# Reordering the start, the last two turns and the tail of a fused attention and sparse feed-forward kernel

**Profile.** The page is one execution under the profiler, slowest core; times in us unless marked ns, Lnnn a source line. Parts: engine busy times, 40 slices in busy tenths (PEclk is TensorE's granted clock), DMA queues, the critical chain, the costliest instruction groups (busy, mean ns, idle before and its releaser), DMA issues.

```text
span 407.6 us, 6626 instructions
## 1 busy us (share of the span) xinstructions
PE 397.9 (98%) x2499; PEld 351.7 (86%) x2499; DVE 325.3 (80%) x568; ACT 195.4 (48%) x403; POOL 143.3 (35%) x197
## 2 busy tenths in 40 slices
PE   8989999999999999999999999999999999999994
PEld 5968888899888988989888898989988898878893
DVE  4964799968978687867979679796887868969896
ACT  4655356422845156360673408542383515634542
POOL 2338204041642336241470426405164233620015
PEclk9999999999999999999999999999999999999998
DMA  4982032600045000730009000360005100010003
GB/s 126 353 243 75 2 103 40 191 2 2 2 115 170 2 0 2 185 100 1 2 11 248 26 2 0 68 167 2 0 2 125 56 2 1 2 51 0 2 0 103
DMA packets 19377, 26.31 MB, mean 65 GB/s; under 512 B 1801, under 2 KB 14994, under 8 KB 19346
## 3 DMA queue, kind: packets, MB, share of 16 engines
q1 hardware_dynamic: 19058, 25.77, 22.4%
q10 hardware_dynamic: 288, 0.13, 0.1%
HBM read 12.52 MB, written 4.20 MB: 41 GB/s over the span
## 4 chain that ended last, share of the span: by engine, by line
PE 87%; DVE 5%; DMA 2%; ACT 2%; POOL 2%; issue 1%; SPq 1%; POOLq 0%; DVEq 0%; ACTq 0%
PE ps_g L1081 8%; PE ps_g L1083 7%; PE ps_g L1082 7%; PE ps_u L1081 7%; PE ps_u L1083 7%; PE ps_u L1082 7%; PE ps_y L1233 6%; PE ps_y L1235 6%; PE ps_y L1234 6%; PE ps_a L1148 4%; PE ps_a L1082 3%; PE ps_a L1083 3%; PE ps_a L1081 3%; PE ps_a L1165 2%; PE ps_a L1166 2%; PE ps_a L1087 2%
## 5 line engine op out<-in xcount | busy, mean ns | idle before, releaser
L481 ACT ACTIVATE sil_all<-ps_g 128x512 f32<-128x512 f32 x64 | 37.9, 593 | 110.6 <-PE ps_g L1083 110.5
L788 DVE TENSOR_TENSOR h_all<-sil_all,ps_u 128x512 f32<-128x512 f32 x64 | 43.7, 683 | 32.2 <-PE ps_u L1083 27.9
L1233 PE MATMUL ps_y<-wd_h,hs_h 128*128 128x256 f32 x224 | 64.5, 288 | 0.1
L1235 PE MATMUL ps_y<-wd_h,hs_l 128*128 128x256 f32 x224 | 62.5, 279 | 0.0
L1234 PE MATMUL ps_y<-wd_l,hs_h 128*128 128x256 f32 x224 | 62.4, 279 | 0.0
L487 ACT ACTIVATE habs<-h_all 128x512 f32<-128x512 f32 x64 | 40.1, 627 | 31.6 <-DVE h_all L788 28.3
L1081 PE MATMUL ps_g<-x1T_h,wgu_h 128*128 128x512 f32 x128 | 51.7, 404 | 0.0
L1081 PE MATMUL ps_u<-x1T_h,wgu_h 128*128 128x512 f32 x128 | 51.5, 402 | 0.0
L1082 PE MATMUL ps_g<-x1T_l,wgu_h 128*128 128x512 f32 x128 | 50.5, 395 | 0.0
L1083 PE MATMUL ps_g<-x1T_h,wgu_l 128*128 128x512 f32 x128 | 50.5, 395 | 0.0
L1083 PE MATMUL ps_u<-x1T_h,wgu_l 128*128 128x512 f32 x128 | 50.5, 395 | 0.0
(11 more groups left out here) (243 smaller groups left out, 987.3 us busy)
## 6 DMA issues: line engine op xcount, KB each, us to landing
xT_in<-in_x_t SPq DMA_DIRECT2D x16, 256.0 KB, 4.8
xin<-in_x SPq DMA_DIRECT2D x8, 512.0 KB, 5.3
qdup<-qk SPq DMA_DIRECT2D x14, 256.0 KB, 3.5
kst<-k SPq DMA_DIRECT2D x28, 128.0 KB, 2.8
out_y<-x SPq DMA_DIRECT2D x7, 512.0 KB, 3.6
h_all<-in_w_gu SPq DMA_DIRECT2D x4, 512.0 KB, 7.3
kst<-qk SPq DMA_DIRECT2D x14, 128.0 KB, 3.8
x<-in_w_down SPq DMA_DIRECT2D x1, 512.0 KB, 9.8
```

What stands on the lines that cost most here:

```text
L481: act.activation(sil[m % 2], ps_g[m % 2][:], ACT.Silu).then_inc(sil_ready, 1)
L788: dve.tensor_tensor(h[g][:, m], sil[m % 2], ps_u[m % 2][:], ALU.mult).then_inc(h_ready, 1)
L1233: pe.matmul(dst, hs_h[g][:, m, cols], wd_h[:, g, j], start=opens, stop=False, skip_group_check=True)
L1235: mm = pe.matmul(dst, hs_l[g][:, m, cols], wd_h[:, g, j], start=False, stop=closes, skip_group_check=True)
```

**Old kernel.**

| What | us |
|---|---|
| Median of 3 runs | 409.46 |
| Lowest and highest | 409.18, 410.49 |
| The profiled execution's own time | 409.73 |
| Its span | 407.6 |
| PE busy | 397.9 (98%) |
| PEld busy | 351.7 (86%) |
| DVE busy | 325.3 (80%) |
| ACT busy | 195.4 (48%) |
| POOL busy | 143.3 (35%) |

**Computes.**

```python
def _L0_attn_ref(x, Wq, Wk, Wv, Wo, Wg, decay_logits, out_scale):
    q = x @ Wq
    gate = softmax(x @ Wg)
    diff = pos[None, :] - pos[:, None]
    causal = (diff > 0)
    expn = maximum(diff - 1, 0)
    blended = 0
    for i in range(3):
        k, v = x @ Wk[i], x @ Wv[i]
        w = sigmoid(decay_logits[i]) ** expn * causal
        scores = einsum('btd,bsd->bts', q, k) * w[None]
        blended += gate[..., i:i + 1] * einsum('bts,bsd->btd', scores, v)
    return blended @ Wo * out_scale

def _L0_ffn_ref(x, w_gate, w_up, w_down):
    h = silu(x @ w_gate) * (x @ w_up)
    h_sparse = the two of every four neighbours with the largest |h|, the others 0
    return h_sparse @ w_down

x = layernorm(x + _L0_attn_ref(x, ...))      # x: 16 x 256 x 256, D = 64, eps 1e-5
x = layernorm(x + _L0_ffn_ref(x, ...))       # hidden width 1024
```

**Patch.** It changes orders and a few operands, and none of the matrix work. In the opening, two of ten warm-up matmuls go, the transpose of the decay powers moves behind the first two projection products, some low parts change places, `wo_h` is cast ahead of the gate weights, and chunk 0's first norm runs ahead of part of chunk 1's query and key evacuation on both ScalarE and VectorE. The addition of epsilon in that norm and in the tail moves from GpSimd to VectorE. In turn 6 (`turn_more` is false) the squares of chunk 7 come ahead of the last silu. In the last turn and the tail, selects, casts, silu and norms change places on ScalarE and VectorE. `norm1` gets a parameter for its tiles; no call passes it.

```diff
             def first_stats():
-                pool.wait_ge(ssq1_done, NT)
+                pool.wait_ge(moment_step, 1)
                 pool.nop(nofuse=True)
-                pool.tensor_scalar(rstd1[:], meanvar[:, :, 1], EPS, None, ALU.add).then_inc(rstd1_step, 1)
-                pool.wait_ge(rstd1_step, 1)
-                pool.tensor_tensor(rstd1[:], rstd1[:], mhalf[:], ALU.pow).then_inc(rstd1_step, 1)
+                pool.tensor_tensor(rstd1[:], ssq1[:], mhalf[:], ALU.pow).then_inc(rstd1_step, 2)
                 pool.wait_ge(rstd1_step, 2)
-                pool.wait_ge(moment_step, 1)
+                pool.wait_ge(moment_step, 2)
                 pool.tensor_tensor(shift1[:], nmean1[:], rstd1[:], ALU.mult).then_inc(first_shift, 1)
...
 
-            def norm1(n):
+            def norm1(n, tiles=POOL_TILES):
                 pool.wait_ge(shift1_ready, n)
...
                 pool.nop(nofuse=True)
-                for t in POOL_TILES:
+                for t in tiles:
                     pool.tensor_scalar(x1[n % 3][:, t], xin[n % 2][:, t], rstd1[:, t:t + 1], shift1[:, t:t + 1],
...
             norm2(CHUNKS - 2, POOL_TILES)
-            for step, tiles in enumerate((slice(0, 2), slice(2, 3), slice(3, 4))):
-                pool.wait_ge(end_mean, tiles.stop)
+            for tiles in (slice(0, 2), slice(2, 3), slice(3, 4)):
+                pool.wait_ge(end_var_ready, tiles.stop)
                 pool.nop(nofuse=True)
-                pool.tensor_scalar(end_rstd[:, tiles], meanvar[:, tiles, 1], EPS, None, ALU.add).then_inc(end_step, 1)
-                pool.wait_ge(end_step, 2 * step + 1)
-                pool.tensor_tensor(end_rstd[:, tiles], end_rstd[:, tiles], mhalf[:, tiles], ALU.pow).then_inc(end_step, 1)
+                pool.tensor_tensor(end_rstd[:, tiles], end_var[:, tiles], mhalf[:, tiles], ALU.pow).then_inc(end_step, 1)
 
...
 
-            def norm1(n):
+            def norm1(n, tiles=ACT_TILES):
                 if n >= 3:
                     act.wait_ge(y_stored[n % 3], n // 3 * 16)
-                normalise(n - 1, xin[n % 2], rstd1, shift1, shift1_ready, x1[n % 3], x1_ready, ACT_TILES)
+                normalise(n - 1, xin[n % 2], rstd1, shift1, shift1_ready, x1[n % 3], x1_ready, tiles)
 
...
                     xT_high(n + 1)
-                silu(c, 1, 3)
-                magnitude(c, 1, 2)
-                squares1(n)
+                    silu(c, 1, 3)
+                    magnitude(c, 1, 2)
+                    squares1(n)
+                else:
+                    squares1(n)
+                    silu(c, 1, 3)
+                    magnitude(c, 1, 2)
                 magnitude(c, 1, 3)
...
                 magnitude(c, 0, 0)
+                hs_high(p, 1, 0)
                 silu(c, 0, 1)
-                hs_high(p, 1, 0)
+                hs_high(p, 1, 1)
                 magnitude(c, 0, 1)
                 silu(c, 0, 2)
-                hs_high(p, 1, 1)
                 magnitude(c, 0, 2)
...
                 magnitude(c, 1, 1)
-                silu(c, 1, 3)
                 magnitude(c, 1, 2)
                 hs_high(c, 0, 0)
+                silu(c, 1, 3)
+                hs_high(c, 0, 1)
                 magnitude(c, 1, 3)
-                hs_high(c, 0, 1)
                 act.wait_ge(y_done, c * PAIRS)
...
             act.activation(early[:], zeros[:, 0:8], ACT.Silu).then_inc(early_done, 1)
-            gate_up_high(0, 0)
             act.wait_ge(scaled_wo, 1)
             high(wo_h[:], wo_s, whi_wo)
+            gate_up_high(0, 0)
             gate_up_high(0, 1)
...
             qk_high(1, 0, ps_g)
-            qk_high(1, 1, ps_g)
             first_norm(0)
             first_norm(1)
+            qk_high(1, 1, ps_g)
             x1T_high(0)
...
                 dve.wait_ge(ssq1_done, NT)
+                dve.tensor_scalar(ssq1[:], meanvar[:, :, 1], EPS, None, ALU.add).then_inc(moment_step, 1)
                 dve.tensor_scalar(nmean1[:], meanvar[:, :, 0], -1.0, None, ALU.mult).then_inc(moment_step, 1)
...
                 dve.wait_ge(rstd1_step, 2)
-                dve.wait_ge(moment_step, 1)
+                dve.wait_ge(moment_step, 2)
                 for t in tiles:
...
                 dve.bn_aggr(meanvar[:, t], moments[:, t]).then_inc(end_mean, 1)
+                dve.wait_ge(end_mean, t + 1)
+                dve.tensor_scalar(end_var[:, t:t + 1], meanvar[:, t, 1:2], EPS, None, ALU.add).then_inc(end_var_ready, 1)
 
...
                 dve.wait_ge(end_mean, t + 1)
-                dve.wait_ge(end_step, 2 * max(t, 1))
+                dve.wait_ge(end_step, max(t, 1))
                 dve.tensor_scalar(x1[c % 3][:, t], ends[t][:, 0:V], meanvar[:, t, 0:1], end_rstd[:, t:t + 1],
...
                 p = c - 1
+                select(p, 1, 0)
                 times_up(c, 0, 0)
-                select(p, 1, 0)
+                select(p, 1, 1)
                 times_up(c, 0, 1)
-                select(p, 1, 1)
                 hs_low(p, 1, 0)
+                hs_low(p, 1, 1)
                 times_up(c, 0, 2)
-                hs_low(p, 1, 1)
                 one_pair(c, 0, 0, 0)
...
                 select(c, 0, 0)
+                select(c, 0, 1)
                 times_up(c, 1, 3)
-                select(c, 0, 1)
                 for k in range(2):
...
                 end_moment(c, 1)
+                end_norm(c, 0)
+                end_norm(c, 1)
                 end_moment(c, 2)
-                end_norm(c, 0)
                 end_moment(c, 3)
-                end_norm(c, 1)
                 end_norm(c, 2)
...
             qk_weights_low(0)
+            xT_low(0, (0,))
             dve.wait_ge(powers_turned, 1)
             dve.tensor_copy(power_rows[:], ps_a[0][0:NK * (NG + 1), 0:P]).then_inc(power_rows_ready, 1)
-            xT_low(0, (0,))
             qk_weights_low(1)
...
             dve.reciprocal(zsum[:], zsum[:]).then_inc(gate_step, 1)
-            xT_low(1, (0,))
             gate(0, 0)
             first_blend(0)
-            xT_low(1, (1,))
+            xT_low(1, (0,))
             gate(0, 1, ps_a[0])
...
             bl_low(0)
+            xT_low(1, (1,))
             low_gate_up(0, 1, 0)
...
             first_mean()
+            first_norm((2, 3))
             qk_low(1, 0, ps_g)
-            first_norm((2, 3))
             qk_low(1, 1, ps_g)
...
                     pe.matmul(bank[:], wqk_h[:, 0, cols], xT_h[:, 0], start=True, stop=False)
+                pe.wait_ge(ident_step, 2)
+                pe.wait_ge(dpow_ready, 1)
+                pe.transpose(ps_a[0][0:NK * (NG + 1), 0:P], dpow[:].rearrange("p k j -> p (k j)"),
+                             ident[:]).then_inc(powers_turned, 1)
                 pe.wait_ge(wlo_qk, 1)
...
                     pe.matmul(bank[:], wqk_l[:, 0, cols], xT_h[:, 0], start=False, stop=False)
+                pe.wait_ge(xT_lo, 1)
+                for bank, cols in both_banks:
+                    pe.matmul(bank[:], wqk_h[:, 0, cols], xT_l[:, 0], start=False, stop=False)
                 pe.wait_ge(whi_qk, 2)
...
                     pe.matmul(bank[:], wqk_h[:, 1, cols], xT_h[:, 1], start=False, stop=False)
-                pe.wait_ge(xT_lo, 1)
-                for bank, cols in both_banks:
-                    pe.matmul(bank[:], wqk_h[:, 0, cols], xT_l[:, 0], start=False, stop=False)
                 for bank, cols in both_banks:
...
             pe.wait_ge(still_set, 1)
-            keep_awake(10, ps_y[0])
-            pe.wait_ge(ident_step, 2)
-            pe.wait_ge(dpow_ready, 1)
-            pe.transpose(ps_a[0][0:NK * (NG + 1), 0:P], dpow[:].rearrange("p k j -> p (k j)"),
-                         ident[:]).then_inc(powers_turned, 1)
+            keep_awake(8, ps_y[0])
             first_qk()
...
             turn_blend(0)
-            pe.wait_ge(xT_lo, 2 * KT)
+            pe.wait_ge(xT_lo, KT + 1)
             qk_part(1, ps_g[0], 0, 0)
...
             project(0, ps_u, False)
+            pe.wait_ge(xT_lo, 2 * KT)
             qk_part(1, ps_g[0], 0, 1)
```

More of the change, by code:

```diff
@@ L126, in seq_postln_kernel @@
         meanvar = sb("meanvar", [P, NT, 2], F32)
-        end_rstd = sb("end_rstd", [P, NT], F32)
+        end_rstd, end_var = sb("end_rstd", [P, NT], F32), sb("end_var", [P, NT], F32)
         early = sb("early", [NK, 8], F32)
@@ L151, in seq_postln_kernel @@
         end_moments, end_mean, end_step = sem("end_moments"), sem("end_mean"), sem("end_step")
+        end_var_ready = sem("end_var_ready")
         moment_step, early_done = sem("moment_step"), sem("early_done")
```

**Effect.** The kernel now needs 1.1% more time.

The changed kernel took 414.07 us (median of 11 runs, 411.57 to 415.82) against 409.81 us before (11 runs, 409.12 to 410.49): a ratio of 1.0106, 95% interval 1.0092 to 1.012. It is slower by about 4.3 us, and its runs lie four times as far apart. The forecast was 410.0 us, at most 411.4 us. One further run of the old kernel beside the experiments, 656.23 us at a granted clock of 0.558, stands apart and is left out of every comparison.

The account below looks back on a forecast made before the run. TensorE, busy for 98% of the span, was taken as the bound, so only its idle time and the tail count. Opening +0.5, chunk 7's norm -0.4, last turn -0.6, tail +1.1 sum to +0.6: about 410.0 us, range 408.2 to 411.4.

Parts of the forecast that it names:

- the earlier start: Opening: two warm-up matmuls fewer and first low products moved ahead gain 0.4 to 0.5 us for the first chunk's projection.
- The copies behind q's low part: Opening: copies start some 1.8 us later, end about 1 us later; TensorE waits, making a 0.5 us gain a 0.5 us loss.
- Its own bad case: Opening: late copies stall the scores by over 1.5 us and the kernel takes 411.3 us.
- The norm that could not come sooner: Opening: first norm runs earlier, so most of the 0.77 us idle before the x1 transposes at 28.57 goes.
- Chunk 7's norm: Last norm of chunk 7: squares end about 1.7 us sooner, TensorE's 0.42 us wait for GpSimd goes, minus 0.4 us.
- The last turn: Before the last gate-times-up product: select fills VectorE's 0.97 us idle, silu is pushed behind a cast; 0.6 us taken back.
- The tail: Tail on VectorE: one moment step with epsilon (about 0.7 us) and one norm (0.45 us) join the chain, plus 1.1 us.

**Why the prediction was wrong.**

**The main cause.** The kernel became 4.3 us slower (409.81 to 414.07 us) because of the opening: with all of the opening's edits undone it took 409.48 us. In the profiled execution 3.9 us arose between chunk 0's x1 transposes and chunk 1's first weighted sum, where TensorE waits for copies that hang on the low part of chunk 1's q, now made behind the first norm on VectorE. About 2.4 us of it is the stall and 1.5 us the granted clock, which fell to half after it. Undoing this exchange gave back 1.9 us (to 412.17 us). What was left is a second cause, the earlier start (two warm-up matmuls fewer and the first projection reordered): with it undone as well the kernel took 409.70 us, equal to before. The two costs do not add up. The exchange alone, put into the old kernel, gave 414.15 us in six runs, the earlier start without the exchange 412.17 us, and both together 414.07 us. Why is open: the one profile of the exchange alone owes 1.95 us to it, and 2.45 us to gate weights that landed late ahead of it.

**The copies behind q's low part.** The prediction named this mechanism: copies start 1.8 us later and end 1 us later, TensorE waits, and the opening is 0.5 us slower on balance. The mechanism was right and the size was off. K's low part, from which the last four copies are made, moved only from 28.13 to 28.87 us, but their requests did not go by it. All eight leave one queue back to back, so the last four requests moved by 2.2 us (29.76 to 31.98 us), exactly as the first did (26.55 to 28.73 us). TensorE waited 0.84 and 1.24 us, and where the scores were done the kernel was 2.59 us behind. Its own bad case of 1.5 us of stall, with 411.3 us, was still too mild.

**The norm that could not come sooner.** The prediction moved the first norm ahead and expected most of TensorE's 0.77 us ahead of the x1 transposes to go. It became 0.89 us. Before the change VectorE had made q's low part at 25.77 us and still stood idle for 0.77 us until GpSimd's reciprocal root came; the norm hung on that root. So the exchange won nothing, and moved q's low part out of an idle stretch, from 25.77 to 27.96 us.

**The clock, missing from the sum.** No term stood for it. In the profiled execution the granted clock went to 0.50 after the two waits, with TensorE busy for only 0.12 us of the microsecond before, and came back at about 39.7 us. The second scores took 0.91 us instead of the 0.51 us at full clock, and from the gate product behind them to the first weighted sum took 3.95 us instead of 2.85 us: 1.5 us in all. With the waits filled by matmuls of zeros the copies landed as late, the clock stayed whole in the profile, and the kernel took 413.02 us, 1.05 us less. In its trace the stretch from the x1 transposes to the first weighted sum took 11.32 us, against 12.82 us in the changed kernel and 8.96 us before. By the Trainium skill (TensorE: Matmul & The Clock Gate, "What's actually happening") a gate passes a share of the clock's pulses by how busy the engine has lately been, and knows only the levels of 1.2 and 2.4 GHz. The trace agrees, with 0.50 and 1.00 as the only levels held for a microsecond or more. The same page of the Trainium skill ("Wait — 56ns, not 53.3ns?") gives 426.7 ns between matmuls of 512 columns at the lower level. The trace agrees here too, with starts at 38.23 and 38.66 us, 0.43 us apart.

**The earlier start, counted as a gain.** The prediction booked 0.4 to 0.5 us for it. TensorE did get through its first work 0.7 us sooner (adding x began at 17.96 instead of 18.65 us), but the first blend hangs on VectorE and ScalarE, whose casts of the gate weights wait for a load that came at the same 18.46 us. Nothing of the 0.7 us arrived. The blend did start 0.3 us sooner, but the cast of `wo_h` did that, moved ahead of the gate weights: from the first cast of the weights to the blend it is 3.01 us with it ahead and 3.32 us with it between, with the old start as with the new. TensorE's wait grew from 1.17 to 1.56 us. Where the weights landed a microsecond later, the wait was 2.8 us and the clock was at half from about 21.6 to 28.5 us; that execution took 412.35 us with q's low part back in its place. The old start is not immune (the one profile of the old kernel with only q's low part moved has a wait of 2.9 us), yet only 3 of the 52 runs of the old kernel beside the experiments lie near 413 us, the rest at 408.9 to 410.9 us. Filling this wait gave back only 0.8 us in four runs. That the early start brings the loss is shown by undoing it; that it does so through this wait is not.

**Behind the opening.** These terms came out in size. Chunk 7's norm: 0.4 us forecast, 0.42 us of waiting gone and 0.59 us gained by the last turn's first product. The last turn: 0.6 us forecast, 0.57 us measured. The tail: 1.1 us forecast, 1.12 us measured from the end's first mask step to the last norm. With the old order of moments and norms the median fell by 1.07 us, less than the scatter of the runs; the trace of the tail shows the same 1.1 us. With the old opening and all of these the kernel took 409.48 us against 409.66 us, so behind the opening gain and loss cancel within the interval (0.9972 to 1.0007).

**What to carry to other kernels.**

Before moving an instruction behind another, look at what it releases on a queue whose requests follow back to back: here all that came behind on that queue moved by the full delay, not only the part that needs it. Look also at what the instruction moved ahead waits for: if it already waited, it gains nothing. Speeding up the start of an engine whose next step hangs on a load makes its wait longer. A new wait on TensorE can cost its clock as well, so price it twice, with the clock whole and with some microseconds of the work behind it at half, and read the scatter and the mean granted clock of the runs as well as the median time.

**What the runs showed of the hardware that was not expected.**

- The granted clock fell after waits of 2.81, 2.91 and 3.06 us, and after waits of 0.84 and 1.24 us with some 0.6 us of scores between them. It did not fall after single waits of 1.56 us and 1.81 us in other profiles, nor after waits of 0.22 and 1.46 us with 0.65 us of scores between them.
- The half clock lasted about 3.4 us after the copies (36.3 to 39.7 us). Around the wait for the first blend it lasted about 6.8 us in one profile (21.6 to 28.5 us, from within the wait) and about 3.4 us in another (24.8 to 28.2 us, from 1.6 us after the wait's end).
- The first gate weights were in use from 18.1 to 18.6 us in all seven profiles in which they were requested at 10.77 us or later, and only from 19.4 to 19.9 us in the three that requested them at 10.61 to 10.67 us. Requested earlier, they landed later. No run here isolates why; it may be chance.
- The eight copies within SBUF took 7.6 us from the first request to the scores that waited for the last (28.73 to 36.36 us). From 30 to 35 us the DMA share was 0.89 to 1.01, at 199 to 247 GB/s.
